# Turning only the neighbour sums at a block's end, with x given transposed too, and a rearranged start of the second phase

**Profile.** How to read it: one execution, slowest core, us unless ns; L and a number is a source line. 1 busy time by engine, 2 the same in 40 slices (tenths; PEclk the granted TensorE clock), 3 DMA queues, 4 the chain that set the end, 5 groups by cost and what they waited for, 6 DMA issues and landing times.

```text
span 946.6 us, 24652 instructions
## 1 busy us (share of the span) xinstructions
PE 831.5 (88%) x9437; PEld 680.2 (72%) x9437; DVE 726.4 (77%) x1670; ACT 498.7 (53%) x1403; POOL 622.7 (66%) x608
## 2 busy tenths in 40 slices
PE   3719875657999999998999999999999999999992
PEld 3619775335777878786888888888888888888871
DVE  9988895885576887877788787878777777787743
ACT  4929996964454444544444544544545445454420
POOL 3768896006777676767777777777767777777500
PEclk9959998776999999999999999999999999999995
DMA  9500000375555565656566665656556656565510
GB/s 310 165 12 1 3 2 1 138 262 154 160 165 169 141 180 163 179 151 180 169 179 169 172 171 165 178 170 174 168 169 176 173 165 186 163 176 162 155 31 16
DMA packets 62445, 137.77 MB, mean 146 GB/s; under 512 B 10646, under 2 KB 36308, under 8 KB 62324
## 3 DMA queue, kind: packets, MB, share of 16 engines
q0 software_dynamic: 34480, 105.55, 39.7%
q1 hardware_dynamic: 27844, 30.60, 9.7%
HBM read 120.07 MB, written 16.03 MB: 144 GB/s over the span
## 4 chain that ended last, share of the span: by engine, by line
PE 66%; ACT 8%; DVE 7%; POOL 7%; issue 6%; DMA 4%; POOLq 0%; DVEq 0%; SPq 0%; ACTq 0%
PE g_ps L983 34%; PE emb_ps L1027 9%; PE win_ps L970 8%; PE grp_ps L953 7%; POOL y_rows L835 4%; POOL words L292 2%; PE banks L606 2%; ACT hi_step L503 2%; DMA y_rows<-y_parts,idx_tab 2%; ACT hi_hotp L497 2%; PE uvT_ps L1005 2%; DVE yp L451 1%; ACT yp L547 1%; DVE stage L467 1%; PE banks L623 1%
## 5 line engine op out<-in xcount | busy, mean ns | idle before, releaser
L835 POOL DMA_INDIRECT y_rows<-y_parts,idx_tab x520 | 500.0, 962 | 183.2 <-issue 137.8
L983 PE MATMUL g_ps<-yp,counts 128*128 128x512 f32 x1617 | 442.6, 410 | 0.0
L868 ACT CAST counts<-win_ps 128x392 fp32r<-128x392 f32 x528 | 230.7, 489 | 301.3 <-PE win_ps L970 300.6
L983 PEld LDWEIGHTS g_ps<-yp,counts 128*128 128x128 f32 x1617 | 287.7, 191 | 48.6
L1093 DVE TENSOR_TENSOR key_hot<-iota_w,pairs 128x784 bf16<-128x784 bf16 x264 | 148.1, 561 | 142.3 <-PE win_ps L970 140.5
L1093 DVE TENSOR_TENSOR lo_hot<-iota_w,pairs 128x1024 bf16<-128x1024 bf16 x264 | 179.6, 680 | 0.0
L970 PE MATMUL win_ps<-key_hot,lo_hot 128*128 128x98 bf16 x2112 | 143.1, 211 | 7.9 <-DVE lo_hot L1093 5.6
L970 PEld LDWEIGHTS win_ps<-key_hot,lo_hot 128*128 128x128 bf16 x2112 | 111.0, 99 | 47.2 <-issue 26.3
L317 POOL TENSOR_TENSOR hi_hotp<-iota_half,hi 128x1600 bf16<-128x1600 bf16 x33 | 93.4, 2861 | 14.0 <-PE banks L606 13.7
L953 PEld LDWEIGHTS grp_ps<-hot,y_rows 128*128 128x128 bf16 x3120 | 86.6, 96 | 21.4 <-DMA y_rows<-y_parts,idx_tab 10.8
L1027 PE MATMUL emb_ps<-w_sb,uvT 128*128 128x256 f32 x392 | 98.0, 394 | 2.9 <-ACT uvT L895 2.9
(11 more groups left out here) (159 smaller groups left out, 790.1 us busy)
## 6 DMA issues: line engine op xcount, KB each, us to landing
y_rows<-y_parts,idx_tab POOLq DMA_INDIRECT x520
y_parts<-stage SPq DMA_DIRECT2D x7, 1152.0 KB, 4.6
xs<-in_x_dram SPq DMA_DIRECT2D x1, 6144.0 KB
xb<-in_x_dram SPq DMA_DIRECT2D x48, 128.0 KB
out_dram<-emb SPq DMA_DIRECT2D x48, 128.0 KB
src_i<-in_src_t_dram SPq DMA_DIRECT2D x1, 784.0 KB, 4.6
y_parts<-stage SPq DMA_DIRECT2D x1, 768.0 KB, 6.1
y_parts<-stage SPq DMA_DIRECT2D x1, 576.0 KB, 3.0
```

Source lines behind the costliest of these rows:

```text
L835: nc.gpsimd.indirect_dma_start(out=y_rows[:, k % RING, t, :], out_offset=None, in_=y_dram[:, :], in_offset=bass.IndirectOffsetOnAxis(ap=id ...
L868: nc.scalar.copy(counts[:, c % 2, :, i * WN:(i + 1) * WN], win_ps[:, i % 2, 0:KEYS].rearrange("p (d s) -> p s d", s=BLOCKS)).then_inc(s_cn ...
L983: last = nc.tensor.matmul(g_ps[:, c % 2, :], counts[:, c % 2, s, :], yp[:, s, :], start=(s == 0), stop=(s == BLOCKS - 1))
```

**Starting point.**

| what | value |
|---|---|
| time, median of 3 | 947.74 us |
| the profiled execution: time, span | 949.81 us, 946.6 us |
| busy over the span: PE, DVE, ACT, POOL | 831.5, 726.4, 498.7, 622.7 us |
| busy 0 to 170 us: PE, DVE, ACT, POOL | 107.1, 144.9, 127.1, 121.2 us |
| busy 170 to 240 us: PE, DVE, ACT, POOL | 46.7, 51.5, 44.1, 20.6 us |
| busy 240 to 880 us: PE, DVE, ACT, POOL | 630.1, 497.0, 307.8, 470.4 us |
| busy 880 to 947 us: PE, DVE, ACT, POOL | 47.6, 33.0, 19.7, 10.6 us |
| granted TensorE clock in these four stretches | 0.90, 0.76, 0.99, 0.86 of full speed |

**Reference program.**

```python
t1 = feat @ W1
msg = t1[src] + feat[src] * feat[dst] @ W2
msg = msg / (sqrt(out_deg[src]) * sqrt(out_deg[dst]))[:, None]
agg = segment_sum(msg, dst)
embed = where(in_cnt > 0, t1 + agg, 0) + b
embed = leaky_relu(embed, 0.01)
embed = embed / max(norm(embed, axis=1), 1e-12)
x = layernorm(x + embed)
```

**Change tried.** x is passed a second time, with each block of 128 nodes transposed (`x_t`). At a dense end VectorE finishes the node-ordered sum, two transposes turn it into PSUM, and VectorE makes u and v transposed from there, straight into uvT. At a gathered end the sum is transposed already: one TensorE product spreads the scale `rs` over the partitions, and VectorE multiplies gT by it and makes u and v. ScalarE's copies of gb and uvT are gone. The weights come one slot later. The first group moves from slot 17 to 26, the step from 7.9 to 7.75 slots a group, and groups are no longer moved out of the way of turns. The last three histogram groups of GpSimd go to VectorE. The first four `pairs` and the first four one-hot tiles are made before the end of phase one. The last two chunks of y are stored in two pieces each.

```diff
-FIRST_SLOT = 17
-SLOTS_A_GROUP = (79, 10)
+FIRST_SLOT = 26
+SLOTS_A_GROUP = (775, 100)
+PARTED = 2
-LATER_TURNS = 'VGVGG' + 'VGVGVSVGVG' * 6 + 'GVGVGVGVGVG'
+LATER_TURNS = 'VGVGG' + 'VGVGVSVGVG' * 6 + 'GVGVGVVVVVV'
...
-                    for c, (b0, b1) in enumerate(X_CHUNKS):
+                    for c in range(CHUNKS - PARTED):
                         sp.wait_ge(s_p2, c + 1)
+                        store(c, 0, PARTS * D)
+                    for c in range(CHUNKS - PARTED, CHUNKS):
+                        sp.wait_ge(s_p1, c + 1)
+                        store(c, 0, 2 * D)
+                    for c in range(CHUNKS - PARTED, CHUNKS):
+                        sp.wait_ge(s_p2, c + 1)
+                        store(c, 2 * D, PARTS * D)
...
+                        if c == CHUNKS - 1:
+                            dve.wait_ge(s_pairs, 2)
+                            place_hots(0, 0)
+                            place_hots(0, 1)
+                            place_hots(1, 0)
                         if c >= 1:
                             last_part(c - 1)
                     last_part(CHUNKS - 1)
+                    place_hots(1, 1)
...
+                        if c == CHUNKS - 2:
+                            act.wait_ge(s_low, 1)
+                            act.wait_ge(s_wtc, len(list_batches))
+                            for Q in range(PAIR_RING):
+                                pair_up(Q)
...
+            FACTORS_AFTER = 6
+            WEIGHTS_AFTER = 8
...
+                        sp.dma_start(xT[:, n % 2, :, :], x_t[at:at + P, :].rearrange("p (h n) -> p h n", n=P)
+                                     ).then_inc(s_xb[n % 2], 16)
                         sp.dma_start(xb[0:m, n % 2, :], x[at:at + m, :]).then_inc(s_xb[n % 2], 16)
...
-                    def turn_sums(b):
-                        for h in range(H):
-                            last = nc.tensor.transpose(grp_ps[:, GAT + h * P:GAT + (h + 1) * P], gb[:, h, :], ident[:, :])
-                    def turn_uv(n):
-                        for i in range(2):
...
+                    def turn_total(n):
+                        _, k, _ = ends[n]
                         if n >= 1:
                             pe.wait_ge(s_uvc, n)
+                        if k == DENSE:
+                            pe.wait_ge(s_total, n + 1)
                             for h in range(H):
+                                last = nc.tensor.transpose(uvT_ps[:, h * P:(h + 1) * P], total[:, h * P:(h + 1) * P],
+                                                           ident[:, :])
+                        else:
+                            at = node_block(n)
+                            last = nc.tensor.matmul(uvT_ps[:, D:D + P], rs[:, at:at + 1].to_broadcast([P, P]),
+                                                    ident[:, :], start=True, stop=True)
                         last.then_inc(s_uvT, 1)
...
-                        for n in ends_due(u, 7):
+                        for n in ends_due(u, WEIGHTS_AFTER):
                             weights(n)
...
+                    def factors(n):
+                        _, k, b = ends[n]
+                        e = n % 2
+                        dve.wait_ge(s_uvT, n + 1)
+                        if k == DENSE:
+                            sumT = uvT_ps[:, 0:D].rearrange("p (h n) -> p h n", n=P)
                         else:
+                            j = b + LAG
+                            dve.wait_ge(s_near, j)
+                            sumT = totalT
+                            nc.vector.tensor_tensor(sumT, gT[:, (j % 2) * H:(j % 2) * H + H, 0:P],
+                                                    uvT_ps[:, D:D + P].unsqueeze(1).to_broadcast([P, H, P]),
+                                                    ALU.mult).then_inc(s_total, 1)
+                            dve.wait_ge(s_total, n + 1)
+                        dve.wait_ge(s_xb[e], (n // 2 + 1) * 32)
                         if n >= 1:
+                            dve.wait_ge(s_prod, n)
+                        nc.vector.tensor_tensor(uvT[:, 0:H, :], sumT, xT[:, e, :, :], ALU.add)
+                        nc.vector.tensor_tensor(uvT[:, H:2 * H, :], sumT, xT[:, e, :, :], ALU.mult).then_inc(s_uvc, 1)
```

More of the change, by code:

```diff
@@ L53, with build @@
 SLOTS = 8
-def build(nc, x, src, dst, w1, w2, bias, src_t, dst_t, starts, spans, out):
+def build(nc, x, src, dst, w1, w2, bias, src_t, dst_t, x_t, starts, spans, out):
     N, D = x.shape
@@ L173, in build, with pair_up, place_hots @@
         wkey = words[:, :].bitcast(F32).rearrange("p (s k e) -> p s k e", k=2, s=SETS)
+        early = ExitStack()
+        pairs = early.enter_context(nc.sbuf_tensor("pairs", [P, PAIR_RING, 2, HT2, 2], BF16))
+        lo_hot = early.enter_context(nc.sbuf_tensor("lo_hot", [P, HOT_RING, HT2, P], BF16))
+        key_hot = early.enter_context(nc.sbuf_tensor("key_hot", [P, HOT_RING, HT2, LKEYS], BF16))
+        early.close()
+        s_pairs = sem("s_pairs"); s_lo = sem("s_lo")
+        CHUNKS = len(X_CHUNKS)
+        STORED = [16 * sum(1 + (c >= CHUNKS - PARTED) for c in range(i, CHUNKS, STAGE)) for i in range(STAGE)]
+        def pair_up(Q):
+            nc.scalar.copy(pairs[:, Q % PAIR_RING, :, :, :],
+                           tab[:, :, Q * HT2:(Q + 1) * HT2].unsqueeze(3).to_broadcast([P, 2, HT2, 2])
+                           ).then_inc(s_pairs, 1)
+        def place_hots(Q, k):
+            cols, hots = ((LKEYS, key_hot), (P, lo_hot))[k]
+            last = nc.vector.tensor_tensor(
+                hots[:, Q % HOT_RING, :, :].rearrange("p t (c two) -> p t c two", two=2),
+                iota_bps[:, 0:cols].rearrange("p (c two) -> p c two", two=2).unsqueeze(1)
+                .to_broadcast([P, HT2, cols // 2, 2]),
+                pairs[:, Q % PAIR_RING, k, :, :].unsqueeze(2).to_broadcast([P, HT2, cols // 2, 2]),
+                ALU.is_equal)
+            if k == 1:
+                last.then_inc(s_lo, 1)
         ph1 = ExitStack()
@@ L260, in _, with store @@
                                  ).then_inc(s_w, 16)
-                    for c, (b0, b1) in enumerate(X_CHUNKS):
-                        sp.wait_ge(s_p2, c + 1)
-                        sp.dma_start(y_dram[b0 * P:b1 * P, :].rearrange("(c p) d -> p c d", p=P),
-                                     stage[:, c % STAGE, 0:b1 - b0, :]).then_inc(s_ystore[c % STAGE], 16)
+                    def store(c, d0, d1):
+                        b0, b1 = X_CHUNKS[c]
+                        sp.dma_start(y_dram[b0 * P:b1 * P, d0:d1].rearrange("(c p) d -> p c d", p=P),
+                                     stage[:, c % STAGE, 0:b1 - b0, d0:d1]).then_inc(s_ystore[c % STAGE], 16)
+                    for c in range(CHUNKS - PARTED):
+                        sp.wait_ge(s_p2, c + 1)
+                        store(c, 0, PARTS * D)
[5 more added lines that the diff above has]
+                        store(c, 2 * D, PARTS * D)
                     sp.wait_ge(s_w, 48)
@@ L677, in ps2 @@
                 return ph2.enter_context(nc.psum_tensor(name, shape, dt))
+            sb2("early_room", [P, PAIR_RING * 2 * HT2 * 2 + HOT_RING * HT2 * (P + LKEYS)], BF16)
             hot = sb2("hot", [P, 2, TILES, W], BF16)
-            pairs = sb2("pairs", [P, PAIR_RING, 2, HT2, 2], BF16)
-            lo_hot = sb2("lo_hot", [P, HOT_RING, HT2, P], BF16)
-            key_hot = sb2("key_hot", [P, HOT_RING, HT2, LKEYS], BF16)
             masks = sb2("masks", [P, 2, 2, LISTS_B, LIST_N], BF16)
@@ L689, in build @@
             edges = sb2("edges", [P, 1], F32)
-            gb = sb2("gb", [P, H, P], F32)
             xb = sb2("xb", [P, 2, D], F32)
-            low_sum = sb2("low_sum", [P, D], F32)
-            uv = sb2("uv", [P, 2, D], F32)
+            xT = sb2("xT", [P, 2, H, P], F32)
+            squares = sb2("squares", [P, D], BF16)
+            total = sb2("total", [P, D], F32)
+            totalT = total[:, :].rearrange("p (h n) -> p h n", n=P)
             uvT = sb2("uvT", [P, 2 * H, P], F32)
             emb = sb2("emb", [P, 2, D], F32)
-            squares = gb[:, 0, :].bitcast(BF16)
             ss = sb2("ss", [P, 2], F32)
@@ L720, in build @@
             s_acc = sem("s_acc")
-            s_pairs = sem("s_pairs")
-            s_lo = sem("s_lo")
             s_win = sem("s_win")
@@ L725, in build @@
             s_dense = sem("s_dense")
-            s_lowsum = sem("s_lowsum"); s_whole = sem("s_whole")
-            s_gb = sem("s_gb")
+            s_lowsum = sem("s_lowsum")
             s_near = sem("s_near")
-            s_g0 = sem("s_g0")
-            s_uv = sem("s_uv"); s_uvT = sem("s_uvT"); s_uvc = sem("s_uvc"); s_prod = sem("s_prod")
+            s_total = sem("s_total"); s_uvT = sem("s_uvT"); s_uvc = sem("s_uvc"); s_prod = sem("s_prod")
             s_emb = sem("s_emb"); s_sq = sem("s_sq"); s_norm = sem("s_norm"); s_v = sem("s_v")
@@ L735, in build @@
             s_out = [sem("s_out0"), sem("s_out1")]
-            GAT = 192
             CW = H * W
@@ L765, in gathered_from @@
```

(95 more changed lines are left out.)

9 lines of the change are left out of this document (removed).

**After the run.** Faster: a run takes 3.1% less time than it did.

The changed kernel took 917.81 us (median of 3 runs, 916.01 to 918.06) against 947.74 us: ratio 0.969, interval 0.9656 to 0.9723, so 29.9 us faster. The profiled execution took 916.01 us with a span of 914.2 us.

A forecast was written before the change was run, and what follows sets the result against it. TensorE's instruction count was taken to bind mostly, with GpSimd's gathers as a floor: 948 - 22 - 3 - 1 - 8 = 914, less some 4, gives 910 us, against 912 us for the gathers; predicted 911 us, between 902 and 923.

The forecast's parts named there:

- the forecast's sum for TensorE: TensorE's time over the whole kernel: 948 - 22 - 3 - 1 - 8 = 914, less some 4 us, 910 us.
- TensorE sets the pace at the ends of blocks: From 240 to 880 us TensorE is busy for 630 of 640 us, so mostly its instruction count sets the pace.
- 146 turns at 0.15 us, about 22 us: At 33 dense and 16 gathered ends, 146 fewer TensorE turns at 0.15 us each save about 22 us.
- Some 4 us of waits for uvT and of the shorter chain: TensorE's waits for uvT and the shorter chain at the end: some 4 us less.
- Three us from the histogram and one from the early one-hots: Before 240 us: histogram groups moved to VectorE end it some 3 us earlier; early one-hots in VectorE's waits bring about 1 us.
- the split stores: The last stores, split, bring perhaps 1.5 us for the gathers.
- The later first group removes most of 10 us of waiting for rows: The later first group should remove most of TensorE's 10 us of waiting for gathered rows; 8 us in the sum.
- Both limits meet: TensorE's 910 us and GpSimd's gather floor of 912 us meet, so TensorE should wait for rows again late in the stage.
- What follows the last group: Work behind the last group of gathered rows, put at 42 us in the gathers' floor of 912 us.
- The 41 us: GpSimd's gathers before the change: it was said to have waited 41 us for the ring.
- VectorE late with the one-hots: VectorE, waiting for turned sums, places one-hots late: 1 us lost in each of 49 ends, about 960 us; slower had chance 0.03.

**Why the prediction was right, and where it was not.**

The forecast was 911 us, between 902 and 923, and 917.8 us was measured: the direction, the size and the place were right. The main cause is that the ends of blocks cost TensorE 24 us less in the trace, in turns and in waits for a ScalarE copy: with both put back the changed kernel takes 933.9 us. It is not faster still because the gathers now set the time.

That the forecast's sum for TensorE, 910 us, came so near is luck in part. With every eighth gather left out, so that TensorE never waits for rows, the kernel took 907.9 us. But the turns had been put 8 us too high, the wait for the copy at 4 us or less where it took 7 to 10, and the waits for rows at 8 where all 10 went. The steps:

**TensorE sets the pace at the ends of blocks: right, and the main cause.** What a block's end costs TensorE fell by 24 us in the trace: 13.8 us in turns and 10.4 us in the products with the weights and their neighbours. Put back together (146 turns, a ScalarE copy that the weights wait for, and the weights one slot sooner), they bring the changed kernel from 917.8 to 933.9 us; the turns alone bring it to 924.9 us. So 16 of the 30 us hang on the ends: 7 on the turns and, put back behind them, 9 on the copy with its sooner weights.

**"146 turns at 0.15 us, about 22 us": mis-sized.** Busy time divided by the count gave 0.15 us; from one start to the next a turn takes 0.108 us, and the product that spreads the scale is two instructions, so 130 vanished: 14 us. With every eighth gather left out, 146 turns put back cost 14.7 us (907.9 to 922.6 us), nearly that price. In the changed kernel with all its gathers they cost only 7, since there the gathers set the time and TensorE has 10 us to spare.

The Trainium skill, "TensorE: Matmul & The Clock Gate", section "Part 4: PE-mode transpose", gives about 275 ns for a 128x128 bf16 transpose in one kernel's context. The length of the fp32 turns in this trace, 272 ns, lies close to it, but the distance between starts, 108 ns, is what a turn costs a busy TensorE.

**"Some 4 us of waits for uvT and of the shorter chain": too small.** The forecast set ScalarE's copies aside because ScalarE is half idle. What counted was not ScalarE's time: in the kernel before, the weights waited for its copy of uvT. At 46 of 49 ends they began within 0.3 us of its end, 55 ns after it in the median. The waits view booked only 6 us of that, because a matmul's row lasts to its modelled end; from TensorE's start times it is 7 us. In the changed kernel with its turns put back, such a copy and the sooner weights cost another 9 us. Why the same wait, taken out of the kernel before by a later slot, brought only 2.3 us (interval 0.3 to 4.4) stays open. In its trace 10.0 us went from products and weights, and 3.6 us came back as waits for gathered rows.

The Trainium skill, "Perfetto Trace Analysis", section "Identifying the Most-Contended Engine", says that the matmuls' busy share is no good measure of how close TensorE is to its roofline, because pipelined instructions look smaller, and points to the work done against the peak and to the busy share of the weight loads. This trace agrees that the matmuls' share misleads: TensorE was shown busy for 98% of the stage (630 of 640 us) while it waited at nearly every end. The busy share of the weight loads did not show this wait either, with 80% of the stage in both traces; the idle time ahead of one group of them did.

**Three us from the histogram and one from the early one-hots: right for the first.** The histogram ended 3.0 us earlier, the first dense product came 4.3 us earlier, the first gather 4.6 us. What the one-hots and the split stores bring by themselves no run shows.

**"The later first group removes most of 10 us of waiting for rows": not in the changed kernel.** There 6.9 us remain, since the gathers set the time, and they are spread over the stage, where the forecast expected waits late in it. Putting the old pacing back cost only 2 us (919.8 us). With turns and copy put back into the changed kernel (933.9 us), so that TensorE sets the time again, 0.2 us remain.

**"Both limits meet": right.** The forecast took 910 us for TensorE and 912 us as the floor that the gathers set. Without every eighth gather the kernel took 907.9 us. With half of the products with the weights left out, 40 us of TensorE, it still took 914.8 us, and the 3 us won are the shorter end behind the last group. So TensorE's limit is about 908 us and that of the gathers, by estimate, about 918: the changed kernel lies at the second, and some 10 us of TensorE's savings bring nothing. The gathers were forecast to run from 210 to 867 us and ran from 210.4 to 864.9 us without a stop. What follows the last group was put at 42 us and took 45.6 (43.5 before), so the span is 914.2 us and not 912; the device time of this execution is 1.8 us longer, and the median another 1.8 us. The 41 us that the forecast read as GpSimd's waiting before are half gap: each of the 67 waits, 0.61 us on average, holds the 0.30 us that stand between any two gathers.

**VectorE late with the one-hots, the way to a slower time: did not happen.** VectorE waits 14.8 us for turned sums over 18 dense ends, and TensorE waits 0.7 us for one-hots.

No run isolates the other 14 us, from 947.7 to 933.9. The trace of the kernel with turns, copy and sooner weights put back shows where they lie: its first dense product comes 3.4 us earlier than before, and its groups of gathered rows take 11.5 us less, since TensorE waits 0.2 us for rows there and 10.0 us before. Which edit removes those waits stays open. The new pacing does not do it alone: given to the kernel before together with the later weights, it made that only 5 to 6 us faster (943.7 us), and 7.9 us of waits for rows remained. That kernel still moves groups out of the way of turns, and its first gather starts at 216.6 instead of 211.1 us; one of these, or something beside them, must count too.

**What to carry to other kernels.**

Price an instruction that is to vanish from a busy engine by the distance between starts, not by its length or its share of busy time, and count the instructions that its replacement really becomes. A full TensorE row can hide a wait at every block: look at the weight loads' idle time and at how long before its use each operand was ready. When an engine works nearly without a stop behind the one that binds, here the gathers at 1.26 us each, its own sum is the next floor, and savings beyond it buy little: here 10 us of TensorE's time. An experiment in a kernel that lies at such a floor shows too low a price for the work of the other engine, as the turns' 7 us against 14.7 show.

**What the runs showed of the hardware.**

An fp32 turn of 128 columns has a length of 272 ns and follows the one before it after 108 ns. A gather of 128 rows of 1.5 KB holds GpSimd for 0.95 us, with 0.30 us before the next where nothing is waited for: 520 of them took 654 us in the changed kernel and 656 us with 40 us less TensorE work.

TensorE's granted clock was at 1.2 GHz behind some single waits for gathered rows, as behind those of 1.99 and 2.46 us in the trace of before, but not behind all: with the later weights in the kernel before, one of 2.88 us at 447.7 us went by without it, and so did two of 1.5 us in the changed kernel.

The last block's x comes late: its load lands so that VectorE waits 2.9 us and TensorE 4.5 us near the end (5.3 and 2.4 us before), as in these rows of the changed kernel's timeline:

```profile
895.50 0.42 DVE L1114 TENSOR_TENSOR uvT<-uvT_ps,xT 128x256 f32<-128x256 f32 x1 [2.93 <-DMA xb<-in_x_dram]
...
896.30 3.57 PE L1023 MATMUL emb_ps<-w_sb,uvT 128*128 128x256 f32 x8 [4.50 <-DVE uvT L1115]
```
